# Key norms in an attention kernel: squares taken by feature and summed on TensorE, in place of squares by token summed on VectorE

## The chip, the core and the metric

The kernel runs on one core of a Trainium2 chip. The metric is the device time of one execution in microseconds (us). A core has TensorE (PE, with its weight loads listed as PEld), VectorE (DVE), ScalarE (ACT), GpSimd (POOL) and a DMA-issuing engine (SP). Each runs its own instruction list in order and waits for the others through semaphores.

## The reference

The input `x` has 8 sequences of 1024 tokens with 128 features. The first half is a gated linear attention with 8 heads of 64 features, the second a mixture of experts; both are wrapped in layer norms and residual sums. What the change touches is the norm of the keys:

```python
q = heads(xn @ Wq)
k = heads(xn @ Wk)
v = heads(xn @ Wv)
alpha = jax.nn.sigmoid(heads(xn @ Wa + ba))
knorm = jnp.linalg.norm(k, axis=-1, keepdims=True)
k = k / jnp.maximum(knorm, NORM_EPS)
def step(S, inp):
    q_t, k_t, v_t, a_t = inp
    S = a_t[..., None] * S + k_t[..., None] * v_t[..., None, :]
    o_t = jnp.einsum('bhji,bhj->bhi', S, q_t)
    return (S, o_t)
```

So for each token and head the squares of the 64 features of `k` are summed, bounded below by 1e-24, and the power -0.5 of it is needed.

## The kernel before, in words

The 8192 tokens are 16 groups of 512 (four tiles of 128 tokens). The attention half works in phases `ph`; each phase has 16 steps, and each engine's list is written out step by step. In phase `ph` the group `ph` has its eight levels of small products (`level`, L436: level `l = step // 2`, half `c = step % 2` of the head pairs, 128 matmuls of 64 rows for levels 0 to 5, each with a weight load; 64 and 32 matmuls for levels 6 and 7). VectorE follows with `merge` (L694, L701) and `update` (L716). A level of TensorE needs the merge and the update of the level before it.

Between the levels TensorE runs "items": projections, transposes and the like. `PLAN` (L36 to L53) lists the items of each step, with the offset of their group: `t`, `a`, `q`, `k` of the coming group (+1) in steps 7 to 14, `v` and `n` of the group itself, `r` and `kv` and `w`/`f` of the group before. All items but `w` and `f` write one of two PSUM banks `PJ[i % 2]` in turn, where `i` is the item's place in the whole list. An item therefore waits until the bank's last user, item `i - 2`, was read: by ScalarE if its kind is in `EVACUATED` (semaphore `evac`), by VectorE if it is in `TAKEN` (semaphore `took`).

The norms before: item `n` (steps 0, 1, 4 and 5 of the group's own phase) multiplies 128 tokens with all of `Wk`, with the tokens on the partitions, in three matmuls of 512 columns (`split3`, L249 to L251). That computes the keys a second time, since item `k` has them by feature. ScalarE squares the bank into `KSQ` (L469), VectorE sums over each head's 64 columns (`sum_squares`, L625) and bounds the sums (`bound_norms`, L629), and GpSimd takes the power (`key_norms`, L519 with the output RN) at step 5. `scale_values` (steps 7 and 8) multiplies the values with RN.

At the end of a phase, step 15, VectorE has `update` of level 7 and then `ffn_normed` of the group before (four `tensor_scalar`, L604 with the output XH, really the buffer XH2). GpSimd has at step 13 `gated_queries` twice (L560), after the seven products of gates (L556) at step 11 and `ffn_roots` (L519). ScalarE copies the keys out of their banks (L463) at steps 13 and 14 and places large diagonals (`place_large`, L491) at steps 12 to 15.

Of the kernel before, what the change touches and what calls it, by code (L numbers as in the profile page):

```python
# [7 lines left out]
ALU = mybir.AluOpType  # L8
ACT = mybir.ActivationFunctionType
AX = mybir.AxisListType  # L10
# [4 lines left out]
NT = 4  # L15
# [20 lines left out]
PLAN = [  # L36
# [15 lines left out]
    [],  # L52
]  # L53
PHASES = range(-1, NG + 2)
EVACUATED = ("t", "a", "k", "q", "n", "r", "x", "l")
TAKEN = ("v", "kv", "o")
banked = [(kind, ph + off, n) for ph in PHASES for step in PLAN for kind, off, n in step
# [23 lines left out]
class AttentionSems:  # L81

    def __init__(self, sem):
        self.link = sem("link")
        self.item = sem("item")
        self.evac = sem("evac")
        self.took = sem("took")
        self.lev = sem("lev")
        self.merged = sem("merged")
        self.placed = sem("placed")  # L90
        self.upd = sem("upd")
        self.o_done = sem("o_done")
        self.ot = sem("ot")
        self.squared = sem("squared")
        self.summed = sem("summed")
        self.n2 = sem("n2")
        self.rn = sem("rn")
        self.tt = sem("tt")
        self.qa = sem("qa")
        self.state = sem("state")  # L100
        self.var_in = sem("var_in")
        self.rs_in = sem("rs_in")
        self.ratio = sem("ratio")
        self.ratio_mid = sem("ratio_mid")
        self.xhat = sem("xhat")
        self.xtmp = sem("xtmp")
        self.xh = sem("xh")
        self.xl = sem("xl")
        self.var_out = sem("var_out")
        self.rs_out = sem("rs_out")  # L110
        self.normed = sem("normed")
        self.x_added = sem("x_added")
        self.var_ffn = sem("var_ffn")
        self.rs_ffn = sem("rs_ffn")
        self.xh2 = sem("xh2")
        self.w_high = sem("w_high")
        self.w_low = sem("w_low")
        self.half = sem("half")
        self.zeroed = sem("zeroed")
# [92 lines left out]
def build(nc, x, Wq, Wk, Wv, Wa, ba, Wo, gamma, beta, gate_w, w_gate, w_up, w_down, sw_gate, sw_up, sw_down,  # L212
# [4 lines left out]
    with top:  # L217
# [36 lines left out]
        with att:  # L254
# [22 lines left out]
            V = sbuf(att, "V", [P, NT, H * DH])  # L277
            KSQ = sbuf(att, "KSQ", [P, 2, GT])
            N2 = sbuf(att, "N2", [P, NT, H])
            RN = sbuf(att, "RN", [P, NT, H])  # L280
# [22 lines left out]
            with nc.Block() as block:  # L303
# [22 lines left out]
                def _(pe):  # L326
                    def item(kind, g, n):
# [9 lines left out]
                        if kind in "kqa":  # L337
# [3 lines left out]
                            last = split3(bank[:, :], WH[:, w, cols], WL[:, w, cols], XH[:, x, :], XL[:, x, :])  # L341
                        elif kind in "nv":
                            w, toks = {"n": 1, "v": 2}[kind], slice(n * P, (n + 1) * P)
                            pe.wait_ge(s.xl, g + 1)
                            last = split3(bank[:, :], XH[:, x, toks], XL[:, x, toks], WH[:, w, :], WL[:, w, :])
                        elif kind == "t":
# [105 lines left out]
                def _(act):  # L452
                    def item(kind, g, n):
# [10 lines left out]
                        elif kind == "q":  # L464
                            last = nc.scalar.activation(Q0[:, n, :], bank[:, :], ACT.Copy)  # L465
                        elif kind == "n":
                            if g * NT + n >= 2:
                                act.wait_ge(s.summed, g * NT + n - 1)
                            last = nc.scalar.activation(KSQ[:, n % 2, :], bank[:, :], ACT.Square)  # L469
                        elif kind == "r":  # L470
# [16 lines left out]
                    def place_large(g, c, l):  # L487
# [5 lines left out]
                        last.then_inc(s.placed, 1)  # L493

                    def take_outputs(g, p):
                        act.wait_ge(s.o_done, g * NP_ + p + 1)
                        nc.scalar.activation(OT[:, p, :], OB[p % 2][:, :], ACT.Copy).then_inc(s.ot, 1)  # L497
# [5 lines left out]
                    for ph in PHASES:  # L503
                        for step in range(2 * NL):
# [3 lines left out]
                            for kind, g, n in items_of(ph, step):  # L508
                                if kind in EVACUATED:
                                    item(kind, g, n)  # L510
                                elif kind == "f":
                                    take_outputs(g, n)
                            if 0 <= ph < NG and step in (10, 11):
                                place_small(ph, step % 2)

                @block.gpsimd
                def _(pool):
# [11 lines left out]
                    def key_norms(g):  # L529
                        pool.wait_ge(s.n2, g + 1)  # L530
                        power(RN[:, :, :].rearrange("p t h -> p (t h)"), N2[:, :, :].rearrange("p t h -> p (t h)"), NT * H, s.rn)
# [29 lines left out]

                    nc.gpsimd.memset(HALF[:, :], -0.5).then_inc(s.half, 1)
                    nc.gpsimd.memset(AT[:, :, :, :], 0.0).then_inc(s.zeroed, 1)
                    pool.wait_ge(s.half, 1)
                    pool.wait_ge(s.w_high, 1)
                    nc.gpsimd.tensor_tensor(WL[:, 0:2, :], RAW[:, 0:2, :], WH[:, 0:2, :].bitcast(F32), ALU.subtract).then_inc(s.w_low, 1)
                    for ph in PHASES:
                        for step in range(2 * NL):
                            has = lambda off: 0 <= ph + off < NG
                            if step == 4 and has(1):  # L570
                                input_roots(ph + 1)
                            elif step == 5 and has(0):
                                key_norms(ph)
# [17 lines left out]
                def _(v):  # L591
# [28 lines left out]

                    def sum_squares(g, n):
                        v.wait_ge(s.evac, EVAC["n", g, n])
                        if n == 0 and g:
                            v.wait_ge(s.rn, g)
                        nc.vector.tensor_reduce(N2[:, n, :], KSQ[:, n % 2, :].rearrange("p (h d) -> p h d", d=DH), AX.X, ALU.add).then_inc(s.summed, 1)  # L625

                    def bound_norms(g):
                        v.wait_ge(s.summed, (g + 1) * NT)
                        nc.vector.tensor_scalar(N2[:, :, :], N2[:, :, :], NORM_EPS ** 2, None, ALU.max).then_inc(s.n2, 1)  # L629

# [73 lines left out]
                    def update(g, c, l):  # L704

                        sz = SIZE[l]
                        if l > 5:
                            v.wait_ge(s.lev, g * 16 + l * 2 + c + 1)
# [13 lines left out]
                    for ph in PHASES:  # L722
                        for step in range(2 * NL):
# [7 lines left out]
                            if step in (0, 1) and has(0):  # L731
                                sum_squares(ph, step)
                            if step in (2, 3) and has(-1):
                                states(ph - 1, step - 2)
                            if step == 4 and has(1):
                                input_statistics(ph + 1)
                            if step in (4, 5) and has(0):
                                sum_squares(ph, step - 2)
                            if step == 5 and has(0):
                                bound_norms(ph)  # L740
                            if step == 6 and has(1):
# [10 lines left out]
                            if step == 15 and has(-1):  # L752
                                ffn_normed(ph - 1)


# [404 lines left out]
```

## Time and profile before

| | us |
|---|---|
| median of 3 runs | 1820.63 (1814.95 to 1825.86) |
| the profiled execution | 1818.18 |
| its span, from the first to the last instruction | 1816.4 |
| attention half, up to about | 1176 |
| one phase of it | about 70 |
| PE busy | 1537.1 (85%) |
| DVE busy | 1208.0 (67%) |
| ACT busy | 694.9 (38%) |
| POOL busy | 706.5 (39%) |

A busy share is an average over two halves with different limits, so the table does not say what a phase waits for. That is read from the order of the instructions within one phase. A row of the timeline gives start, length, engine, line, what is written from what, how many instructions were merged into the row, and in brackets the idle time before it with what ended it. "issue" there means that the engine waited for nothing that the profile shows.

### The profile page before, as it was taken

The page shows a single profiled execution, that of the slowest core. Times are in us where ns is not written, and L with a number is a line of the kernel's source. Part 1 is how long each engine was busy: PE and PEld are TensorE (multiplying, and loading weights), DVE is VectorE, ACT ScalarE, POOL GpSimd, SP SyncE. Part 2 cuts the span into 40 slices and gives each one's busy share as a digit, 9 for nine tenths or more (in the row PEclk, how much of TensorE's full clock was granted, in tenths as well). Part 3 has the DMA queues.
Part 4 walks back from the last instruction along what each step waited for, and adds up shares of the span by engine and source line. Part 5 has one row for each costly group of instructions (what it writes and reads, how often), then busy time and mean ns, then how long its engine had stood idle before and what let it go on. Part 6 is the DMA issues. An engine that isn't in the chain of part 4 may idle for free. (4 is left out here: it accounts for less than half of the span.)

```text
span 1816.4 us, 77013 instructions
## 1 busy us (share of the span) xinstructions
PE 1537.1 (85%) x34768; PEld 1166.9 (64%) x34768; DVE 1208.0 (67%) x2710; ACT 694.9 (38%) x1145; POOL 706.5 (39%) x506
## 2 busy tenths in 40 slices
PE   4778878887877887878888777579999999999998
PEld 3566666666766766766666666556666666666665
DVE  1556666566666566556655665477888887888875
ACT  3414424324334234144243342334444444444443
POOL 4413423333243244134332431144455444454444
PEclk9788988889999989988888898689999999999999
DMA  6000000000000000000000000000000000000000
GB/s 172 4 4 4 4 5 4 4 4 4 5 4 4 4 4 3 4 3 4 4 4 4 4 4 4 23 1 7 6 6 12 6 6 6 6 6 12 6 6 12
DMA packets 18947, 17.44 MB, mean 10 GB/s; under 512 B 2672, under 2 KB 16080, under 8 KB 18656
## 3 DMA queue, kind: packets, MB, share of 16 engines
q1 hardware_dynamic: 18656, 12.92, 2.5%
q8 instruction: 261, 4.28, 1.0%
q14 instruction: 30, 0.25, 0.0%
HBM read 8.72 MB, written 4.19 MB: 7 GB/s over the span
## 5 line engine op out<-in xcount | busy, mean ns | idle before, releaser
L1018 POOL TENSOR_TENSOR HGL<-HG,HGH 128x512 fp32r<-128x512 f32 x192 | 248.8, 1299 | 298.6 <-ACT HGH L1003 298.0
L436 PE MATMUL L<-KQ 64*32 64x16 f32 x23552 | 285.2, 195 | 90.9 <-issue 87.6
L436 PEld LDWEIGHTS L<-KQ 64*32 64x32 f32 x23552 | 253.7, 112 | 167.3 <-issue 156.4
L716 DVE TENSOR_TENSOR KQ<-KQ,TT 128x1024 f32<-128x1024 f32 x192 | 266.3, 1387 | 65.6 <-PE L L436 64.3
L519 POOL TENSOR_TENSOR RS<-VE,HALF 128x4 f32<-128x4 f32 (+1 forms) x48 | 60.6, 1262 | 535.9 <-DVE VE L615 324.9
L701 DVE COPY_PREDICATED DIAG<-MASK,L 128x256 f32<-128x256 uint32 x160 | 88.6, 554 | 202.2 <-PE L L436 199.0
L998 ACT ACTIVATE SG<-G 128x512 f32<-128x512 f32 x224 | 134.0, 598 | 191.5 <-PE G L251 190.0
L1044 DVE TENSOR_TENSOR TU<-SG,U 128x512 f32<-128x512 f32 x176 | 120.3, 683 | 86.5 <-PE C L958 81.7
L1003 ACT ACTIVATE HGH<-HG 128x512 fp32r<-128x512 f32 x192 | 120.7, 629 | 86.7 <-DVE HG L1046 84.5
L249 PE MATMUL PJ<-XH,WL 128*128 128x512 f32 x192 | 93.5, 487 | 37.5 <-ACT Q L465 30.6
L1046 DVE TENSOR_TENSOR HG<-TU,C 128x512 f32<-128x512 f32 x176 | 120.9, 687 | 6.1
L519 POOL TENSOR_TENSOR RN<-N,HALF 128x32 f32<-128x32 f32 x16 | 86.8, 5428 | 89.4 <-DVE N L629 89.4
L461 ACT ACTIVATE AL<-PJ,BA 128x512 f32<-128x512 f32 x64 | 44.0, 688 | 200.4 <-PE PJ L251 200.1
L249 PE MATMUL G<-MXH,GUL 128*128 128x512 f32 x224 | 95.3, 425 | 10.3 <-PEq L936 7.7
L497 ACT ACTIVATE OT<-OB 128x512 f32<-128x512 f32 x64 | 38.3, 598 | 166.5 <-PE OB L401 165.9
L469 ACT ACTIVATE KSQ<-PJ 128x512 f32<-128x512 f32 x64 | 38.2, 597 | 161.4 <-PE PJ L251 161.4
L560 POOL TENSOR_TENSOR KQ<-Q,AL 128x1024 f32<-128x1024 f32 x32 | 90.6, 2851 | 0.0
L970 PE MATMUL Y<-HGH,WDL 128*128 128x512 f32 x192 | 90.5, 471 | 0.0
L251 PE MATMUL U<-MXH,GUH 128*128 128x512 f32 x224 | 89.2, 398 | 0.0
L251 PE MATMUL G<-MXH,GUH 128*128 128x512 f32 x224 | 88.9, 397 | 0.0
L250 PE MATMUL G<-MXL,GUH 128*128 128x512 f32 x224 | 88.4, 395 | 0.0
L249 PE MATMUL U<-MXH,GUL 128*128 128x512 f32 x224 | 88.4, 394 | 0.0
(136 smaller groups left out, 3291.2 us busy)
## 6 DMA issues: line engine op xcount, KB each, us to landing
out<-X SPq DMA_DIRECT2D x16, 256.0 KB, 2.3
GUR<-in_L_ffn_w_gate SPq DMA_DIRECT2D x1, 704.0 KB, 17.7
GUR<-in_L_ffn_w_up SPq DMA_DIRECT2D x1, 704.0 KB, 5.6
WD<-in_L_ffn_w_down SPq DMA_DIRECT2D x1, 704.0 KB, 4.8
MASK<-const_masks SPq DMA_DIRECT2D x1, 320.0 KB, 4.1
X<-in_L_attn_x SPq DMA_DIRECT2D x1, 256.0 KB, 2.8
OT<-in_L_attn_Wq SPq DMA_DIRECT2D x1, 256.0 KB, 3.0
OT<-in_L_attn_Wk SPq DMA_DIRECT2D x1, 256.0 KB, 3.8
```

Source lines behind the costliest of these rows:

```text
L249: nc.tensor.matmul(out, wl, xh, start=True, stop=False)
L251: return nc.tensor.matmul(out, wh, xh, start=False, stop=True)
L436: last = nc.tensor.matmul(L[b:b + wide, 2 * c + h, n * many:(n + 1) * many], k, q, start=True, stop=True)
L519: nc.gpsimd.tensor_tensor(out, base, HALF[:, 0:n], ALU.pow).then_inc(made, 1)
L560: nc.gpsimd.tensor_tensor(KQ[:, g % 2, 0, pairs_of(c), :], Q0[:, pairs_of(c), :], AL[:, pairs_of(c), :], ALU.mult).then_inc(s.qa, 1)
L716: nc.vector.tensor_tensor(kq, kq, gates, ALU.mult).then_inc(s.upd, 1)
L970: nc.tensor.matmul(out, WDL[:, f, :], HGH[:, f % (LAG + 1), :], start=(f == 0), stop=False)
L998: nc.scalar.activation(SG[0:rows, f % 2, :], G[f % 2][0:rows, :], ACT.Silu).then_inc(s.silu_done, 1)
L1003: nc.scalar.activation(HGH[:, (f - 1) % (LAG + 1), :], HG[:, (f - 1) % (LAG + 1), :], ACT.Copy).then_inc(s.hgh_done, 1)
L1018: nc.gpsimd.tensor_tensor(HGL[:, f % (LAG + 1), :], HG[:, f % (LAG + 1), :], HGH[:, f % (LAG + 1), :].bitcast(F32), ALU.subtract).then_inc ...
L1044: nc.vector.tensor_tensor(TU[:, f % 2, :], SG[:, f % 2, :], U[f % 2][:, :], ALU.mult).then_inc(s.tu_done, 1)
L1046: nc.vector.tensor_tensor(HG[:, f % (LAG + 1), :], TU[:, f % 2, :], C[f % 2][:, :], ALU.mult).then_inc(s.hg_done, 1)
```

## The change

The keys by feature are already in `KQ[:, g % 2, 1, n, :]` after item `k`. ScalarE now squares these (`square_keys`), and item `n` becomes four matmuls, one for each tile of tokens, with the squares as weights and a constant two-column matrix `HEADS` (ones in rows 0 to 63 of column 0 and in rows 64 to 127 of column 1) as the moving operand. Each gives the sums of two heads for 128 tokens: 8 columns in a bank for one `n`. VectorE reads these 8 columns from the bank, with the bound in the same instruction (`bound_norms`). `sum_squares` goes. In `PLAN`, `n` 0 and 1 move to step 15 of the phase before, `n` 2 and 3 to steps 0 and 1; `key_norms` moves from step 5 to step 2. The kind `n` changes from `EVACUATED` to `TAKEN`.

```diff
 PLAN = [
-    [("n", 0, 0)],
-    [("n", 0, 1), ("r", -1, 0), ("r", -1, 1)],
+    [("n", 0, 2)],
+    [("n", 0, 3), ("r", -1, 0), ("r", -1, 1)],
...
-    [("f", -1, 0), ("f", -1, 1), ("n", 0, 2)],
-    [("w", -1, 2), ("w", -1, 3), ("n", 0, 3), ("l", -2, 0)],
+    [("f", -1, 0), ("f", -1, 1)],
+    [("w", -1, 2), ("w", -1, 3), ("l", -2, 0)],
...
-    [],
+    [("n", 1, 0), ("n", 1, 1)],
 ]
-EVACUATED = ("t", "a", "k", "q", "n", "r", "x", "l")
-TAKEN = ("v", "kv", "o")
+EVACUATED = ("t", "a", "k", "q", "r", "x", "l")
+TAKEN = ("v", "kv", "o", "n")
...
+                        elif kind == "n":
+                            pe.wait_ge(s.half, 4)
+                            pe.wait_ge(s.squared, g * NP_ + n + 1)
+                            for t in range(NT):
+                                last = nc.tensor.matmul(bank[:, 2 * t:2 * t + 2], KSQ[:, n % 2, t * P:(t + 1) * P], HEADS[:, :], start=True, stop=True)
...
-                        elif kind == "n":
-                            if g * NT + n >= 2:
-                                act.wait_ge(s.summed, g * NT + n - 1)
-                            last = nc.scalar.activation(KSQ[:, n % 2, :], bank[:, :], ACT.Square)
...
+                    def square_keys(g, n):
+
+                        if g * NP_ + n >= 2:
+                            before = (g, n - 2) if n >= 2 else (g - 1, n + 2)
+                            act.wait_ge(s.item, ITEM["n", before[0], before[1]] + 1)
+                        act.wait_ge(s.evac, EVAC["k", g, n])
+                        nc.scalar.activation(KSQ[:, n % 2, :], KQ[:, g % 2, 1, n, :], ACT.Square).then_inc(s.squared, 1)
...
+                            if 0 <= ph + 1 < NG and step in (13, 15):
+                                square_keys(ph + 1, step - 13)
+                                square_keys(ph + 1, step - 12)
...
-                    def sum_squares(g, n):
-                        v.wait_ge(s.evac, EVAC["n", g, n])
+                    def bound_norms(g, n):
+                        v.wait_ge(s.item, ITEM["n", g, n] + 1)
                         if n == 0 and g:
                             v.wait_ge(s.rn, g)
-                        nc.vector.tensor_reduce(N2[:, n, :], KSQ[:, n % 2, :].rearrange("p (h d) -> p h d", d=DH), AX.X, ALU.add).then_inc(s.summed, 1)
-
-                    def bound_norms(g):
-                        v.wait_ge(s.summed, (g + 1) * NT)
-                        nc.vector.tensor_scalar(N2[:, :, :], N2[:, :, :], NORM_EPS ** 2, None, ALU.max).then_inc(s.n2, 1)
+                        bank = PJ[ITEM["n", g, n] % 2]
+                        nc.vector.tensor_scalar(N2[:, :, 2 * n:2 * n + 2], bank[:, 0:2 * NT].rearrange("p (t h) -> p t h", h=2),
+                                                NORM_EPS ** 2, None, ALU.max).then_inc(s.took, 1)
...
+                        if l == 1:
+                            v.wait_ge(s.squared, g * NP_ + 2 * c + 2)
...
                             if step in (0, 1) and has(0):
-                                sum_squares(ph, step)
+                                bound_norms(ph, step + 2)
...
-                            if step in (4, 5) and has(0):
-                                sum_squares(ph, step - 2)
-                            if step == 5 and has(0):
-                                bound_norms(ph)
...
                             if step == 15 and has(-1):
                                 ffn_normed(ph - 1)
+                            if step == 15 and has(1):
+                                bound_norms(ph + 1, 0)
+                                bound_norms(ph + 1, 1)
```

On GpSimd, three small fills of `HEADS` stand at the start ahead of the fill of `AT`, and `key_norms` waits for `took` of the last `n`.

## Rows read from the trace of the kernel before

**Rows 1.** The page: busy time by engine, and the queue that loads instructions.
```profile
PE 1537.1 (85%) x34768; PEld 1166.9 (64%) x34768; DVE 1208.0 (67%) x2710; ACT 694.9 (38%) x1145; POOL 706.5 (39%) x506
...
q8 instruction: 261, 4.28, 1.0%
```

**Rows 2.** Windows: length, busy time (instructions) of PE, PEld, DVE, ACT, POOL, granted clock, DMA.
```profile
513.00:583.00 70.00, 56.31 (x2026) 45.75 (x2025) 45.85 (x97) 24.64 (x41) 24.81 (x17) 0.93 0.02 4
...
1176.00:1816.00 640.00, 609.87 (x2352) 405.70 (x2352) 514.06 (x1220) 282.29 (x470) 301.75 (x227) 0.98 0.03 8
```

**Rows 3.** Waits: who waited for whom, total us, times, longest.
```profile
PEld L L436 <- issue: 184.9, 281, 2.4
```

**Rows 4.** Timeline across one end of a phase, PE, POOL and DVE.
```profile
505.27 1.15 PE L436 MATMUL L<-KQ 64*64 64x64 f32 x32
506.35 1.29 PE L436 MATMUL L<-Q,KQ 64*32 64x32 f32 x128
507.24 5.02 POOL L560 TENSOR_TENSOR KQ<-Q,AL 128x1024 f32<-128x1024 f32 x2
507.57 0.50 PE L249 MATMUL PJ<-WH,XL 128*128 128x512 f32 x1
507.61 5.25 DVE L604 TENSOR_SCALAR XH<-X,MV,RS 128x128 f32<-128x128 f32 x4
508.46 0.27 PE L436 MATMUL L<-Q,KQ 64*32 64x32 f32 x10
512.77 0.68 DVE L694 TENSOR_TENSOR DIAG<-L,SAME 128x512 f32<-128x512 f32 x1
513.62 1.23 PE L436 MATMUL L<-KQ 64*32 64x16 f32 x125
```

**Rows 5.** Timeline near the end of the attention half: the same four instructions.
```profile
1140.00 1.11 DVE L604 TENSOR_SCALAR XH<-X,MV,RS 128x128 f32<-128x128 f32 x4
```

**Rows 6.** Groups by shape: busy us, mean ns, idle time before and its cause.
```profile
L469 ACT ACTIVATE KSQ<-PJ 128x512 f32<-128x512 f32 x64 | 38.2, 597 | 161.4 <-PE PJ L251 161.4
...
L625 DVE TENSOR_REDUCE N<-KSQ 128x8 f32<-128x512 f32 x64 | 43.5, 679 | 52.9 <-ACT KSQ L469 52.9
...
L629 DVE TENSOR_SCALAR N<-N 128x32 f32<-128x32 f32 x16 | 2.9, 182 | 0.6
```

**Rows 7.** Timeline: weight loads of eight small matmuls, at full and at half clock.
```profile
1036.84 1.09 PEld L377 LDWEIGHTS PJ<-GW,XT 128*128 128x128 f32 x8
...
1172.72 1.78 PEld L377 LDWEIGHTS PJ<-GW,XT 128*128 128x128 f32 x8 [1.15 <-issue]
```

**Rows 8.** Timeline, PE alone: three stalls at issue, one after the other.
```profile
578.77 1.26 PE L436 MATMUL L<-Q,KQ 64*32 64x32 f32 x125 [0.71 <-issue]
...
582.36 0.39 PE L251 MATMUL PJ<-WH,XH 128*128 128x512 f32 x1 [1.67 <-issue]
...
586.93 0.30 PE L436 MATMUL L<-KQ 64*32 64x16 f32 x8 [1.76 <-issue]
```

**Rows 9.** Timeline: the first of the 14 phase ends that have `ffn_normed`.
```profile
155.93 1.15 PE L436 MATMUL L<-KQ 64*64 64x64 f32 x32
160.09 3.14 DVE L604 TENSOR_SCALAR XH<-X,MV,RS 128x128 f32<-128x128 f32 x4
165.05 1.26 PE L436 MATMUL L<-KQ 64*32 64x16 f32 x128
169.22 0.55 PE L355 MATMUL PJ<-ident,KQ 128*128 128x128 f32 x3
```

**Rows 10.** Timeline: the last of these 14 phase ends.
```profile
1074.94 1.15 PE L436 MATMUL L<-KQ 64*64 64x64 f32 x32
1079.41 3.14 DVE L604 TENSOR_SCALAR XH<-X,MV,RS 128x128 f32<-128x128 f32 x4
1083.27 0.90 PE L436 MATMUL L<-KQ 64*32 64x16 f32 x85
1086.35 0.66 PE L355 MATMUL PJ<-ident,KQ 128*128 128x128 f32 x4
```

**Rows 11.** Timeline: four transposes at half clock.
```profile
518.90 1.09 PE L355 MATMUL PJ<-ident,KQ 128*128 128x128 f32 x4
```

More of the change, by code:

```diff
@@ L94, in __init__ @@
         self.squared = sem("squared")
-        self.summed = sem("summed")
-        self.n2 = sem("n2")
         self.rn = sem("rn")
@@ L278, in build @@
             KSQ = sbuf(att, "KSQ", [P, 2, GT])
+            HEADS = sbuf(att, "HEADS", [P, 2])
             N2 = sbuf(att, "N2", [P, NT, H])
@@ L341, in item @@
                             last = split3(bank[:, :], WH[:, w, cols], WL[:, w, cols], XH[:, x, :], XL[:, x, :])
-                        elif kind in "nv":
-                            w, toks = {"n": 1, "v": 2}[kind], slice(n * P, (n + 1) * P)
+                        elif kind == "v":
+                            toks = slice(n * P, (n + 1) * P)
                             pe.wait_ge(s.xl, g + 1)
-                            last = split3(bank[:, :], XH[:, x, toks], XL[:, x, toks], WH[:, w, :], WL[:, w, :])
+                            last = split3(bank[:, :], XH[:, x, toks], XL[:, x, toks], WH[:, 2, :], WL[:, 2, :])
+                        elif kind == "n":
[3 more added lines that the diff above has]
+                                last = nc.tensor.matmul(bank[:, 2 * t:2 * t + 2], KSQ[:, n % 2, t * P:(t + 1) * P], HEADS[:, :], start=True, stop=True)
                         elif kind == "t":
@@ L529, in key_norms @@
                     def key_norms(g):
-                        pool.wait_ge(s.n2, g + 1)
+                        pool.wait_ge(s.took, TOOK["n", g, NP_ - 1])
                         power(RN[:, :, :].rearrange("p t h -> p (t h)"), N2[:, :, :].rearrange("p t h -> p (t h)"), NT * H, s.rn)
@@ L562, in _ @@
                     nc.gpsimd.memset(HALF[:, :], -0.5).then_inc(s.half, 1)
+                    pool.wait_ge(s.half, 1)
+                    nc.gpsimd.memset(HEADS[:, :], 0.0).then_inc(s.half, 1)
+                    for h in range(2):
+                        pool.wait_ge(s.half, 2 + h)
+                        nc.gpsimd.memset(HEADS[rows(h), h:h + 1], 1.0).then_inc(s.half, 1)
+                    pool.wait_ge(s.half, 4)
                     nc.gpsimd.memset(AT[:, :, :, :], 0.0).then_inc(s.zeroed, 1)
-                    pool.wait_ge(s.half, 1)
+                    pool.wait_ge(s.zeroed, 1)
                     pool.wait_ge(s.w_high, 1)
@@ L571, in _ @@
                                 input_roots(ph + 1)
-                            elif step == 5 and has(0):
+                            elif step == 2 and has(0):
                                 key_norms(ph)
```

## The prediction

> **What bounds the kernel now.** The page comes first: PE is busy for 85% of the span, DVE for 67% [rows 1]. The windows then split this. The half after 1176 us has no work of the change; its 640 us stay. The attention half consists of phases of about 70 us, in each of which PE is busy for some 56 us and DVE for 46 [rows 2]. So DVE has a third of a phase to spare, and an instruction taken from it gains nothing by itself. PE's own waits come next: the largest of the attention half is "issue", 184.9 us over 281 stalls [rows 3]. Its pattern is seen where three stalls follow each other, at 578.77, 582.36 and 586.93 us [rows 8]: in between lie about 128 matmuls each, with as many weight loads, so 256 instructions, and the starts are 3.59 and 4.57 us apart. The instruction queue moved 4.28 MB in 261 packets, 16 KB each [rows 1]. 128 matmuls of a level take 1.2 us when nothing stalls (506.35 to 507.57 [rows 4]). I read this as: instructions arrive in blocks of 256, one block ahead, and no block follows its predecessor in under about 3.6 us. A phase has some 2026 matmuls [rows 2], 15.8 blocks, so 57 of its 70 us are the least that this supply allows. PE is bound partly by its own work, partly by this supply.
>
> [...]
>
> Last I read the end of a phase in order of time [rows 4]. PE runs level 7 of half 1 (505.27), level 0 of half 0 (506.35), the old n 0 (507.57), level 0 of half 1 (508.46), the old n 1 and the transposes r, and reaches level 1 at 513.62. During this DVE sits in ffn_normed, from 507.61 to 512.86, and only then merges level 0 (512.77). So DVE is late here, and level 1 just meets it. The four tensor_scalar took 5.25 us beside GpSimd's two gated_queries (507.24 to 512.26); at 1140.00 they took 1.11 us [rows 5]. They end when GpSimd's second product has ended, so their end is set by GpSimd's chain, which the change leaves alone. [...]
>
> **What is removed.** On DVE 64 reductions of 679 ns, 43.5 us, and 16 bounds of 182 ns, 2.9 us [rows 6]. On PE 64 items of three 512-column matmuls; one holds PE for 0.89 us (507.57 to 508.46 [rows 4]), 3.6 us in a phase. ScalarE's 64 squares of 597 ns [rows 6] are not removed but moved, and read SBUF instead of a bank.
>
> **What is added.** On PE 64 items of four matmuls. The nearest row is the item of the same form with 8 moving columns: four matmuls show as eight instructions whose weight loads take 1.09 us, at half clock 1.78 us [rows 7]. I take 1.1 us, since the weight loads set it and not the columns: 4.4 us in a phase, 0.8 more than before, and 20 more matmuls, 0.16 of a block. Below it could be no less than eight of the 10 ns steps of a level (1.2 us for 128 [rows 4]), 0.1 us; above it is 1.8. On DVE 64 small bounds out of a bank; the bound of 32 columns took 182 ns [rows 6], I take 0.2 us, bounded by 0.1 and the 0.68 of a full bank. DVE is lighter by 33 us in all, or 2.1 us in a phase, which by the first part is worth nothing as such. The fills at the start lie beside the loading of the weights: nothing, or half a microsecond without it. key_norms at step 2 instead of 5 finds GpSimd idle, and RN is ready earlier than scale_values wants it: nothing; should it push input_roots at step 4, its cost would be below 1 us.
>
> **What is moved, and the new wait.** ScalarE's squares of n 0 and 1 stand before place_large and the copies of k 2 and 3, so these are 1.2 us later, and PE's n 0, which needs the bank of k 2, starts some 0.35 us late. That is hidden by what follows. n 2 at step 0 takes the bank of n 0. This bank is released no longer by ScalarE but by DVE, in bound_norms, and this stands on DVE behind ffn_normed. Behind the waiting n 2 on PE are queued level 0 of half 1, n 3, r 0, r 1 and level 1, on which everything in the next phase hangs. Before, all but the last of these ran while DVE sat in ffn_normed.
>
> Its price, counted from the start of level 7 of half 1. There are 14 phase ends with an ffn_normed and a coming group; the first and the last are [rows 9] and [rows 10]. ffn_normed ends at 7.3 us (163.23 - 155.93) in the first, 7.6 in the last, 6.98 in the mean of the 14. Level 1 starts at 9.12 in the first, 8.33 in the last, 8.77 in the mean. After the change PE has finished level 7 (1.1), n 0 and n 1 (0.35 + 2.2) and level 0 of half 0 (1.2) at 4.9 us. n 2 can start at 6.98 + 0.2 (bound) + 0.1 (hand-over) = 7.3: a wait of 2.4 us. Then follow n 2 (1.1), level 0 of half 1 (1.2), n 3 (1.1) and eight transposes with a hand-over (2 x 0.66 [rows 10] and 0.1): level 1 starts at 12.1, which is 3.4 us later than now.
>
> Some of this comes back. Between level 1 and the transpose r 2 PE loses time to issue now: the mean of the 14 ends is 13.33 - 8.77 = 4.56 us (4.17 and 3.08 in the first and last [rows 9, 10]), while level 1 and kv take 2.4 us without a stall. Having waited, PE has a block in hand. Since blocks of 128 matmuls still need 3.6 us each, I leave 0.8 us of stalls: r 2 then starts at 12.1 + 2.4 + 0.8 = 15.3 against 13.33, 2.0 us later. Steps 4 and 5 lose two old items of 0.89 us. Where the supply of blocks sets the pace that gives nothing, elsewhere 1.8 us; I take a third, 0.6. So a phase end costs 2.0 - 0.6 = 1.4 us, 14 of them 20 us, and the first two groups, without ffn_normed, 0.5 us each for the longer items: +21 us. The profiled execution took 1818.2 us, 2.4 below the median of the runs shown (1820.6). 1818.2 + 21 = 1839; from the median 1842, which I give.
>
> **The rivals.**
> 1. The wait is paid in full: the supply gives nothing back and steps 4 and 5 give nothing. For it: the stalls fall where blocks end, which need not be behind the wait. Against it: there are stalls of 1 to 2 us in nearly every one of these stretches. 14 x 3.4 + 1 = 49 us: 1870.
> 2. The pause lowers PE's clock. After the stall before 516.78 four transposes took 1.09 us instead of 0.66 [rows 10, 11]. If each pause of 2.4 us is followed by half clock, n 2 and n 3 cost 0.7 more each, the eight transposes 0.9, 2.3 us in a phase end, so 14 x (1.4 + 2.3) + 1 = 53: 1874. Against it: after the stall of 1.67 us before 582.36 the next matmul of 512 columns took 0.39 us, no more than those at full clock [rows 8].
> 3. The supply of blocks hides nearly all: the pause costs no more than the stalls that it replaces, and steps 4 and 5 return their whole 1.8 us: 14 x (3.4 - 1.4 - 1.8) + 1 = 4 us: 1825.
> 4. Faster. The block in hand removes all of the 2.2 us of stalls between level 1 and r 2 and 1 us more before level 2, and steps 4 and 5 give 1.8: 14 x (3.4 - 2.2 - 1 - 1.8) = -22: 1798. It decides from the point at which the relief behind the pause is over 3.4 us in a phase. For it: PE spends 185 us at issue. Against it: 26 more matmuls stand in the stretch, so each block ends earlier.
> 5. The change does not do what it says. The two-column matrix gives the same sums, and no row can change that, so only the form could fail: the small items may take 1.8 us as at half clock; this falls into rival 2.
>
> **How the numbers follow.** The forecast has a chance of 0.45, rival 1 0.14, rival 2 0.11, rival 3 0.18, rival 4 0.12. A measurement of this kernel can tell about 0.5% from no change, which is 9 us. Slower by more than that are the forecast but for its lower edge (0.42) and rivals 1 and 2 (0.25): 0.67. Within it are rival 3 and that edge: 0.21. Faster is rival 4: 0.12. The range runs from 1812, just below rival 3, to 1872, between rivals 1 and 2, and leaves out rival 4 and half of rival 2, less than 0.2.
>
> **What the profile after would show.** Right: a wait of n 2's first matmul of about 2.4 us at each phase end, ended by DVE's bound of N2 that follows XH; level 1 about 3.4 us later behind level 7; items n of 1.1 us; 16 phases longer by 1 to 2 us each; less issue time on PE. Wrong: XH ending before PE arrives at n 2 (then nothing is paid), phases shorter than 70 us, or a granted clock in them below 0.85.

## The result and the profile after

| | before | after |
|---|---|---|
| median | 1821.5 us (4 runs) | 1879.34 us (1874.26 to 1885.22, 4 runs) |
| ratio, 95% interval | | 1.0322 (1.0278 to 1.0365) |
| span of the profiled execution | 1816.4 | 1883.1 |
| granted clock, mean | 0.919 | 0.876 |

The change makes the kernel 58 us slower. 21 us were forecast, with a range up to 1872. A second measurement, in another session, gave 1.0337 (run e6 below). The two profiled executions lie 66.7 us apart and not 58, as the one after is the longest of its four.

The page after, the lines that answer to [rows 1]:

```profile
PE 1593.1 (85%) x35088; PEld 1242.0 (66%) x35088; DVE 1181.8 (63%) x2694; ACT 690.9 (37%) x1145; POOL 708.3 (38%) x509
...
PEclk8788888878879879787798797859999999999999
...
q8 instruction: 263, 4.31, 0.9%
```

DVE lost 26 us of work (33 were forecast), and PE gained 56. The form of the operations that went in and out (groups by shape; compare [rows 6]):

```profile
L349 PE MATMUL PJ<-HEADS,KSQ 128*128 128x2 f32 x512 | 90.3, 302 | 41.7 <-DVE N L643 41.1 <-ACT KQ L467 0.6
...
L643 DVE TENSOR_SCALAR N<-PJ 128x8 f32<-128x8 f32 x64 | 9.2, 160 | 55.9 <-PE PJ L349 55.9
```

46.4 us on DVE have become 9.2. PE now stands idle for 41 us ahead of items n until DVE has written N. The waits give the count:

```profile
PE PJ L349 <- DVE N L643: 41.1, 14, 3.5
```

These are the 14 phase ends with an `ffn_normed`, 2.9 us each; 2.4 had been forecast. The first of them, rows of PE, DVE and POOL in the timeline (compare [rows 9]):

```profile
166.26 1.15 PE L440 MATMUL L<-KQ 64*64 64x64 f32 x32
...
167.34 1.95 PE L349 MATMUL PJ<-HEADS,KSQ 128*128 128x2 f32 x16
167.34 5.63 POOL L571 TENSOR_TENSOR KQ<-Q,AL 128x1024 f32<-128x1024 f32 x2
...
169.21 1.29 PE L440 MATMUL L<-Q,KQ 64*32 64x32 f32 x128
...
170.70 3.13 DVE L621 TENSOR_SCALAR XH<-X,MV,RS 128x128 f32<-128x128 f32 x4
173.75 0.23 DVE L643 TENSOR_SCALAR N<-PJ 128x8 f32<-128x8 f32 x2
...
173.96 1.87 PE L349 MATMUL PJ<-HEADS,KSQ 128*128 128x2 f32 x8 [3.46 <-DVE N L643]
...
175.76 1.55 PE L440 MATMUL L<-Q,KQ 64*32 64x32 f32 x128
...
177.24 1.86 PE L349 MATMUL PJ<-HEADS,KSQ 128*128 128x2 f32 x8
...
180.42 1.45 PE L440 MATMUL L<-KQ 64*32 64x16 f32 x128
```

The order is the one that was forecast: PE has level 0 of half 0 done, XH (the four instructions of `ffn_normed`) ends 0.9 us behind GpSimd's products, the bound of N follows, and n 2 starts 7.7 us after level 7. What differs is behind it. Two items took 1.87 us together ahead of the pause (167.34 to 169.21) and 1.80 us each behind it. Level 1 starts 14.16 us behind level 7 instead of 12.1.

The windows of the 13 whole phases from the first of these ends to the last show more of it. Columns: length, busy time (instructions) of PE, PEld, DVE, ACT, POOL, granted clock, DMA. Before, then after:

```profile
157.00:1076.00 919.00, 748.70 (x26340) 615.54 (x26336) 566.85 (x1207) 330.21 (x546) 324.90 (x221) 0.89 0.02 4
```
```profile
169.20:1135.90 966.70, 789.83 (x26598) 673.81 (x26598) 547.94 (x1195) 326.58 (x546) 328.68 (x222) 0.83 0.02 4
```

A phase grew from 70.7 to 74.4 us, and the granted clock fell from 0.89 to 0.83. Every clock record of the two traces is either 1.00 or 0.50 (82 records before, 92 after); in these windows the records at 0.50, called half clock here, cover 194.6 us before (21%) and 324.3 us after (34%). Windows of 2 us behind another of these ends, in the kernel after:

```profile
542.00:544.00 2.00, 1.83 (x120) 1.70 (x119) 2.00 (x2) 1.17 (x3) 2.00 (x2) 1.00 0.00 0
544.00:546.00 2.00, 0.36 (x15) 0.23 (x15) 2.00 (x1) 0.00 (x0) 2.00 (x1) 0.53 0.00 0
546.00:548.00 2.00, 0.90 (x5) 0.90 (x5) 1.72 (x7) 0.00 (x0) 0.12 (x1) 0.50 0.00 0
548.00:550.00 2.00, 2.00 (x108) 1.98 (x109) 0.17 (x1) 0.00 (x0) 0.00 (x0) 0.50 0.04 8
...
562.00:564.00 2.00, 2.00 (x101) 1.67 (x102) 0.00 (x0) 1.20 (x2) 0.00 (x0) 0.50 0.00 0
564.00:566.00 2.00, 2.00 (x85) 1.96 (x75) 1.41 (x2) 0.00 (x0) 0.00 (x0) 0.85 0.03 8
```

PE pauses in the second and third window, and half clock (a granted clock of 0.50) stays for 20 us (544.14 to 564.62 in the clock records), though PE is busy again from 547. These windows do not say that the pause brings the half clock; e1 and e7 below bear on that.

### The profile page after: what moved, and what is told of

It reads as the page before. It is cut to its first block and busy times, and to the rows that moved or that the text cites. A ratio compares the mean times of both kernels' runs of the same rounds, so it can differ in the third digit from the quotient of the medians.

```text
span 1883.1 us, 77640 instructions
## 1 busy us (share of the span) xinstructions
PE 1593.1 (85%) x35088; PEld 1242.0 (66%) x35088; DVE 1181.8 (63%) x2694; ACT 690.9 (37%) x1145; POOL 708.3 (38%) x509
## 5 line engine op out<-in xcount | busy, mean ns | idle before, releaser
L440 PE MATMUL L<-KQ 64*32 64x16 f32 x23552 | 291.4, 197 | 98.1 <-issue 96.6
L440 PEld LDWEIGHTS L<-KQ 64*32 64x32 f32 x23552 | 258.4, 115 | 172.5 <-issue 164.1
L733 DVE TENSOR_TENSOR KQ<-KQ,TT 128x1024 f32<-128x1024 f32 x192 | 277.7, 1447 | 61.6 <-PE L L440 59.5
L1014 ACT ACTIVATE SG<-G 128x512 f32<-128x512 f32 x224 | 134.2, 599 | 198.9 <-PE G L249 194.6
L349 PE MATMUL PJ<-HEADS,KSQ 128*128 128x2 f32 x512 | 90.3, 302 | 41.7 <-DVE N L643 41.1
L472 ACT ACTIVATE KTOK<-PJ 128x512 f32<-128x512 f32 (+1 forms) x64 | 34.9, 545 | 224.6 <-PE PJ L359 223.6
L349 PEld LDWEIGHTS PJ<-HEADS,KSQ 128*128 128x128 f32 x512 | 86.3, 258 | 45.8 <-DVE N L643 42.7
L986 PE MATMUL Y<-HGH,WDL 128*128 128x512 f32 x192 | 90.8, 473 | 0.0
L571 POOL TENSOR_TENSOR KQ<-Q,AL 128x1024 f32<-128x1024 f32 x32 | 89.5, 2817 | 0.0
```

What stands on the lines that cost most here:

```text
L349: last = nc.tensor.matmul(bank[:, 2 * t:2 * t + 2], KSQ[:, n % 2, t * P:(t + 1) * P], HEADS[:, :], start=True, stop=True)
L440: last = nc.tensor.matmul(L[b:b + wide, 2 * c + h, n * many:(n + 1) * many], k, q, start=True, stop=True)
L733: nc.vector.tensor_tensor(kq, kq, gates, ALU.mult).then_inc(s.upd, 1)
L986: nc.tensor.matmul(out, WDL[:, f, :], HGH[:, f % (LAG + 1), :], start=(f == 0), stop=False)
L1014: nc.scalar.activation(SG[0:rows, f % 2, :], G[f % 2][0:rows, :], ACT.Silu).then_inc(s.silu_done, 1)
```

## The experiments

All ratios are to the kernel before, measured beside each run on the same chip. The kernel before took 1821 to 1843 us in the different sessions, so ratios are compared, not microseconds.

### What the pause is worth, and what makes it

Theory A: the loss is the pause at n 2 with its half clock. Theory B: it is the new items themselves.

**e1, bounds first**

```diff
-                            if step == 15 and has(-1):
-                                ffn_normed(ph - 1)
                             if step == 15 and has(1):
                                 bound_norms(ph + 1, 0)
                                 bound_norms(ph + 1, 1)
+                            if step == 15 and has(-1):
+                                ffn_normed(ph - 1)
```

> Edit: the changed kernel, but at step 15 VectorE's two bound_norms stand ahead of ffn_normed, so that the bank of n 0 is released before it. Theory A (the pause of PE at n 2, and the half clock that follows it, are the loss): the pause goes, the granted clock returns to about 0.92 and the time to within 10 us of the kernel before, 1815 to 1830. Theory B (the new items themselves are the loss, by their 20 more matmuls in a phase and their longer stay on PE): the time stays at 1865 or more, with clock near 0.88.

Measured: 1.0092 (1.0058 to 1.0125), clock 0.881. The wait of PE for N is gone; of it remains, in the group by shape:

```profile
L349 PE MATMUL PJ<-HEADS,KSQ 128*128 128x2 f32 x512 | 85.9, 294 | 3.8 <-DVE N L643 2.1 <-issue 1.0 <-ACT KQ L467 0.6
```

So the order of two calls on VectorE carries 2.3 to 2.5% of the 3.2 to 3.4, some 43 us, about as much as the waiting itself (41 us). Theory A is right in that the pause is the larger part. It is wrong on the clock: it expected 0.92 and the whole loss back, and 0.9% and nearly all of the half clock stay. In the windows of the 13 whole phases and of one phase end (PE starts n 2 at 682.72, after a gap of 0.42 us):

```profile
170.80:1117.60 946.80, 792.15 (x26597) 674.35 (x26596) 548.45 (x1194) 326.49 (x546) 332.80 (x223) 0.84 0.02 4
...
680.00:682.00 2.00, 2.00 (x127) 1.98 (x128) 2.00 (x1) 1.49 (x3) 2.00 (x2) 1.00 0.01 4
682.00:684.00 2.00, 1.58 (x43) 1.47 (x30) 2.00 (x4) 0.00 (x0) 2.00 (x1) 0.79 0.03 8
684.00:686.00 2.00, 2.00 (x130) 1.91 (x131) 2.00 (x5) 0.00 (x0) 0.79 (x1) 0.50 0.04 8
```

The clock falls here too, from 1.00 to 0.50, without the pause. The traces of the runs side by side, as means of the 14 phase ends (the last column over the 13 whole phases; in e3, e7 and e15 the added wide matmuls stand ahead of n):

| | PE idle from level 7 to item n, us | granted clock from n to level 1 | from n to level 1, us | from level 7 to level 1, us | time at half clock in a phase, us |
|---|---|---|---|---|---|
| before (n is n 0) | 0.2 | 0.94 | 6.2 | 8.8 | 15.0 |
| after (n is n 2) | 3.0 | 0.50 | 6.8 | 14.1 | 24.9 |
| e1, bounds first | 0.3 | 0.54 | 7.1 | 11.7 | 23.9 |
| e3, pause filled | 0.4 | 0.86 | 5.1 | 12.7 | 19.7 |
| e7, wide matmuls beside the items | 0.0 | 0.92 | 6.1 | 12.4 | 15.8 |
| e16, wait alone | 4.6 | 0.61 | 6.0 | 13.0 | 19.7 |
| e15, wait alone, filled | 0.9 | 0.95 | 4.9 | 11.6 | 14.4 |

So in e16, which adds only the wait, the pause of 4.6 us alone brought the clock of this stretch from 0.94 to 0.61, but in the changed kernel the half clock is there without it (0.54 in e1). With wide matmuls ahead of the new items it is nearly gone from this stretch (0.92 in e7).

**e2 and e16, the wait alone** (the same kernel, in two sessions on one chip)

```diff
                         elif kind in "nv":
+                            if kind == "n" and n == 0 and g >= 2:
+                                pe.wait_ge(s.xh2, g - 1)
```

> Edit: the kernel before, with one more wait: PE's old item n 0 of group g (g from 2 on) waits until VectorE's ffn_normed at the end of the phase before has ended. Nothing else of the change. Theory A: this alone costs 35 to 60 us, 1855 to 1880, and the granted clock falls from 0.92 to about 0.88. Theory B: it costs under 15 us, since what stands behind the wait was to meet VectorE's lateness anyway.

> Edit: the kernel before with the wait alone, a second time, beside the filled one on the same chip. Both theories: 1.022 to 1.029 as the first time.

Measured: 1.0255 (1.0212 to 1.0298), clock 0.896, and 1.0323 (1.029 to 1.0357), clock 0.898. The second lies above what was expected of it. The wait without any other part of the change costs as much as the change does, or nearly, though its pause is longer: PE is idle for 4.6 us in it, against 3.0 in the changed kernel. The run shows what such a wait can cost, not the share of it in the change; that is read from e1. One phase end of e16:

```profile
530.04 1.15 PE L438 MATMUL L<-KQ 64*64 64x64 f32 x32
...
531.12 1.29 PE L438 MATMUL L<-Q,KQ 64*32 64x32 f32 x128
...
532.38 5.18 DVE L606 TENSOR_SCALAR XH<-X,MV,RS 128x128 f32<-128x128 f32 x4
...
537.65 0.77 PE L249 MATMUL PJ<-WH,XL 128*128 128x512 f32 x1 [5.25 <-issue]
...
538.22 0.63 PE L250 MATMUL PJ<-WL,XH 128*128 128x512 f32 x1
```

The profile calls the idle time "issue", but its end at 537.65 follows XH's end at 537.56: it is the added wait. Behind it the wide matmul of L250 takes 0.63 us at a clock of 0.50; at 1.00 it took 0.40 in the mean of the kernel before.

**e15, the wait alone, with its pause filled**

```diff
                             if kind == "n" and n == 0 and g >= 2:
+                                for _ in range(14):
+                                    nc.tensor.matmul(OB[1][:, :], WH[:, 0, 0:P], XH[:, x, :], start=True, stop=True, skip_group_check=True)
                                 pe.wait_ge(s.xh2, g - 1)
```

> Edit: the kernel before with the wait alone (old item n 0 waits for ffn_normed), and 14 matmuls of 512 columns ahead of that wait, whose results nobody reads: 14 x 0.235 = 3.3 us at full clock, about the length of the pause. If half clock behind the pause is half of its price, 1.010 to 1.018 and the half-clock time in a phase falls from 23 us to under 17; if the waiting is all, 1.023 to 1.030.

Measured: 1.0176 (1.0144 to 1.0208), clock 0.920, on the chip of e16. The same place in this kernel:

```profile
530.58 1.29 PE L440 MATMUL L<-Q,KQ 64*32 64x32 f32 x128
...
531.80 3.48 PE L345 MATMUL OB<-XH,WH 128*128 128x512 f32 x14
532.50 3.20 DVE L608 TENSOR_SCALAR XH<-X,MV,RS 128x128 f32<-128x128 f32 x4
...
535.75 0.50 PE L249 MATMUL PJ<-WH,XL 128*128 128x512 f32 x1 [0.47 <-DVE XH L608]
...
536.09 0.39 PE L250 MATMUL PJ<-WL,XH 128*128 128x512 f32 x1
```

In the 13 whole phases the time at half clock is 14.4 us a phase, against 19.7 in e16: it fell as expected, from a lower start. 196 matmuls that nobody needs make the kernel faster by 1.5%, some 27 us or 1.9 us in each of 14 phase ends. The larger part of that goes with the half clock: in the traces level 1 comes 1.4 us sooner behind level 7 (11.6 against 13.0), 1.1 of them behind the start of n 0, at a clock of 0.95 against 0.61, and the other 0.25 because XH ended sooner. The remaining 32 us, 2.3 in each, are the waiting. Rival 2 had put the half clock behind such a pause at 2.3 us.

**e3, the changed kernel with its pause filled**

```diff
+                        if kind == "n" and n == 2 and g >= 2:
+                            for _ in range(9):
+                                nc.tensor.matmul(OB[1][:, :], WH[:, 0, 0:P], XH[:, x, :], start=True, stop=True, skip_group_check=True)
                         if i >= 2:
```

> Edit: the changed kernel, with nine matmuls of 512 columns on TensorE ahead of the wait of n 2 (g from 2 on), whose results nobody reads. At full clock they take 9 x 0.235 = 2.1 us, less than the pause. Theory A1 (half clock after the pause is a good part of the loss): the clock returns to about 0.91 and the time falls by 20 to 30 us, to 1850 to 1860. Theory A2 (the pause itself is all, the clock costs nothing because the stretch behind it is paced by the supply of instructions): time within 8 us of the changed kernel's 1879, whatever the clock.

Measured: 1.0243 (1.0203 to 1.0282), clock 0.896, against 1.032 to 1.034 unfilled. It gives back 0.8 to 0.9%, some 15 us: less than A1 expected, in the same direction as e15, and more than the 8 us that A2 allowed, though the intervals of the two runs touch. The clock came to 0.896 and not to 0.91. In ten of the 14 phase ends n 2 starts more than 0.2 us behind XH (0.13 in the kernel after), so there the nine matmuls held it up themselves.

**e8, products later**

```diff
                                 if has(1):
+                                    if has(-1):
+                                        pool.wait_ge(s.xh2, ph)
                                     gated_queries(ph + 1, 0)
```

> Edit: the changed kernel, order of VectorE untouched, but GpSimd waits with its two gated_queries (step 13) until ffn_normed of the same phase has ended. If ffn_normed is late only because it runs beside GpSimd's products, its four instructions take 1.1 us instead of 3 to 5, the pause at n 2 goes, and the time is that of the kernel with the bounds first, 1.005 to 1.012 of the kernel before. If it is late by its own length or by its wait for the root, the pause stays and the time is 1.03 or more, since the products come later too.

Measured: 1.0131 (1.0067 to 1.0196), just above the range for a pause that goes and far below the other. One phase end:

```profile
315.23 1.11 DVE L623 TENSOR_SCALAR XH<-X,MV,RS 128x128 f32<-128x128 f32 x4
...
315.84 1.29 PE L440 MATMUL L<-Q,KQ 64*32 64x32 f32 x128
...
316.25 0.23 DVE L645 TENSOR_SCALAR N<-PJ 128x8 f32<-128x8 f32 x2
316.42 4.66 POOL L571 TENSOR_TENSOR KQ<-Q,AL 128x1024 f32<-128x1024 f32 x2 [4.84 <-DVE XH L623]
...
317.06 1.65 PE L349 MATMUL PJ<-HEADS,KSQ 128*128 128x2 f32 x8
```

With GpSimd idle the four instructions take 1.11 us (3.12 to 5.20 in the kernel after), and n 2 finds its bank free. So the pause came from VectorE waiting beside GpSimd's product, as the prediction read it from [rows 4, 5]. With both repairs the time is that of e1:

> Edit: the changed kernel with both repairs: bounds ahead of ffn_normed on VectorE, gated_queries behind it on GpSimd. Theory A and D: each alone had taken the pause away (1.009 and 1.013), so together they give no more than the better one, 1.005 to 1.012. If a rest of the pause was left with either, 0.995 to 1.003.

Measured (e12): 1.0087 (1.0033 to 1.0141). In the kernel before, the same edit as in e8 does nothing, so as far as this edit can tell VectorE's lateness cost it nothing:

> Edit: the kernel before with the one wait that helped the changed kernel: GpSimd's gated_queries (step 13) wait until ffn_normed has ended. Nothing of the change. If VectorE's lateness at a phase end costs the kernel before anything, it gains up to 0.2 us in each of 14 ends plus the merges behind them, 0 to 10 us (ratio 0.995 to 1.000). If the supply of instructions hides it, 1.000; if the later products hold up level 1, 1.005 or more.

Measured (e9): 1.0007 (0.9982 to 1.0031).

### The controls

> Edit: none, the kernel before, for a trace from the same chip as the runs beside it. Both theories: the time of the kernel before on this chip; granted clock 0.91 to 0.92 if the clock of the other kernels is lowered by their own form, near 0.89 if the chip lowers it.

> Edit: none, the changed kernel beside the others on one chip. Both theories: ratio to the kernel before 1.03, about 57 us over it, so that the kernel with the bounds first (19 us over) had taken back some 40 us and the one with the filled pause (45 us over) some 12.

Measured: e5 1825.69 us with clock 0.923; e6 1.0337 (1.0278 to 1.0395), clock 0.875. e5 is a single run. Both ran on one chip, so the clock of 0.92 against 0.88 belongs to the kernel and not to the chip.

### The 0.9% that stay without the pause

**e7, wide matmuls beside the items** (the edit to e1)

```diff
+                            if g >= 2:
+                                for _ in range(3):
+                                    nc.tensor.matmul(OB[1][:, :], WH[:, 0, 0:P], XH[:, x, :], start=True, stop=True, skip_group_check=True)
                             for t in range(NT):
...
```

> Edit: the kernel with the bounds first, with three matmuls of 512 columns ahead of every item n (g from 2 on), whose results nobody reads: the new items plus the columns of the old. Theory C (the 19 us that remain without the pause come from the clock, since the new items move 2 columns where the old moved 1536 and the engine is granted its full clock less often): the clock rises from 0.88 to 0.90 or more and the time stays within 10 us of the kernel without them, although PE has 56 x 0.7 = 39 us more to do. Theory D (the remaining 19 us are PE's longer items and the later keys, not the clock): the time rises by 25 to 40 us, to 1.023 to 1.03 of the kernel before.

Measured: 1.0267 (1.0211 to 1.0323), clock 0.903. By its time theory D is right, and by its clock theory C: the half clock does come with the new items (0.92 from n to level 1 with the wide matmuls, 0.54 without them, in the table above). The run does not tell what the half clock costs, since the added work, 39 us, is larger than the effect; the ratio is 1.75% above that of e1, some 32 us.

**e10, one pass instead of two** (the edit to e1; the fills of `HEADS` change with it)

```diff
-            KSQ = sbuf(att, "KSQ", [P, 2, GT])
-            HEADS = sbuf(att, "HEADS", [P, 2])
+            KSQ = sbuf(att, "KSQ", [P, 2, GT], F32R)
+            HEADS = sbuf(att, "HEADS", [P, 2], F32R)
```

> Edit: the kernel with the bounds first, and KSQ and HEADS in the type in which TensorE needs one instruction and one weight load where fp32 needs two: four matmuls for an item instead of eight. Theory D (the 0.9% left without the pause are PE's longer items): an item falls from 1.1 us to about 0.5, 2.2 us in a phase, and the time to 0.99 to 1.00 of the kernel before. Theory C (it is the half clock that small matmuls bring): the time falls by less than 10 us, to 1.004 to 1.009, with the clock at 0.88 as before the edit.

Measured: 1.0017 (0.9992 to 1.0042), clock 0.892. The items are half as many instructions, 256 matmuls and 256 weight loads against 512 and 512 in e1:

```profile
L349 PE MATMUL PJ<-HEADS,KSQ 128*128 128x2 f32 x256 | 44.3, 285 | 9.7 <-DVE N L643 7.9 <-issue 1.2 <-ACT KQ L467 0.6
```

PE has 42 us less in them, and the kernel is 0.75% or 14 us faster. So most of the 0.9% is the form of the items. The result lies between what theory D and theory C gave, and it does not separate them: the edit takes length and instructions away, and the half clock falls with it, from 23.9 to 19.7 us a phase.

**e14 and e13, other places** (`PLAN` with n at steps 1, 3, 4 and 5, a third buffer of KSQ; in two passes and in one)

```diff
-    [("n", 0, 2)],
-    [("n", 0, 3), ("r", -1, 0), ("r", -1, 1)],
-    [("kv", -1, 0), ("r", -1, 2), ("r", -1, 3), ("x", -2, 0)],
-    [("w", -1, 0), ("w", -1, 1), ("kv", -1, 1)],
-    [("f", -1, 0), ("f", -1, 1)],
-    [("w", -1, 2), ("w", -1, 3), ("l", -2, 0)],
+    [],
+    [("r", -1, 0), ("r", -1, 1), ("n", 0, 0)],
+    [("kv", -1, 0), ("r", -1, 2), ("r", -1, 3), ("x", -2, 0)],
+    [("w", -1, 0), ("w", -1, 1), ("kv", -1, 1), ("n", 0, 1)],
+    [("f", -1, 0), ("f", -1, 1), ("n", 0, 2)],
+    [("w", -1, 2), ("w", -1, 3), ("n", 0, 3), ("l", -2, 0)],
```

> Edit: the same places, but in two passes as the changed kernel has them. If place matters: 0.995 to 1.004. If length matters: 1.007 to 1.012, as with the bounds first.

> Edit: the changed kernel, one pass for the sums (as before), and items n 0 to 3 at steps 1, 3, 4 and 5 of their own phase instead of 15, 15, 0, 1; a third buffer of KSQ, ScalarE's squares at steps 13, 13, 15 and 2, VectorE's bounds at 1, 3, 4 and 5, the power at step 5. No bank is released behind ffn_normed. If place matters (steps 1 to 5 have stalls at issue that hide half a microsecond, step 15 has none), 0.985 to 0.997 of the kernel before, faster than both. If only length matters, as the one-pass kernel before it, 0.998 to 1.004.

Measured: e14 1.0124 (1.0081 to 1.0167), e13 1.005 (1.003 to 1.0069). Two passes against one are again 0.74% apart, and neither is better than e1 and e10 at the places of the change; both lie just above the ranges that were given for "only length matters". So other places gain nothing, and the form of the items again makes the difference. The old places (n at steps 0, 1, 4 and 5) say the same:

> Edit: the changed kernel, but n 0 to 3 at the old steps 0, 1, 4 and 5 of their own phase, with ScalarE's squares 2 and 3 at steps 0 and 1, VectorE's bounds at 0, 1, 4, 5 and the power at step 5. The bank of n 0 is then wanted by r 0, two items later than now, and VectorE releases it behind ffn_normed and one merge (0.7 us). Theory A: a shorter pause of 1 to 2 us in each phase end, 1830 to 1855. Theory B (the form of the items): no difference from the changed kernel, 1870 or more.

Measured (e4): 1.0112 (1.0071 to 1.0154). No version beats the kernel before.

### The supply of instructions

**e11, one block more**

```diff
+                            if kind == "n" and n == 0 and g >= 2:
+                                for _ in range(2):
+                                    for at in range(0, GT, SMALL):
+                                        for h in range(2):
+                                            k = KQ[rows(h), x, 1, 0, at:at + SMALL]
+                                            q = KQ[rows(h), x, 1, 0, at:at + SMALL // 2]
+                                            nc.tensor.matmul(OB[h][at % P:at % P + SMALL, 0:SMALL // 2], k, q, start=True, stop=True, skip_group_check=True)
```

> Edit: the kernel before with 128 more small matmuls (as hardware counts them; 32 rows of weights, 16 columns, the form of a level) ahead of the old item n 0 of 14 groups, 256 instructions each time, whose results nobody reads. A level of 128 takes 1.2 us where nothing stalls. If PE is paced there by the supply of instructions in blocks of 256, at 3.6 us or more each, they cost about 14 x 3.6 = 50 us (1.028). If it is paced by its own work, 14 x 1.2 = 17 us (1.009).

Measured: 1.0264 (1.0215 to 1.0314). 48 us for 14 such insertions are 3.4 us each, where the matmuls by themselves take 1.2. From the start of the first to the start of the last of them it is 3.4 us in the mean of the 14, of which PE stands idle for 2.0. Some of the 48 us can be the clock, which is at half for 22.3 us of a phase against 15.0 before, but the stall stands inside the added matmuls, at full clock in eight of the 14:

```profile
538.09 0.31 PE L349 MATMUL OB<-KQ 64*32 64x16 f32 x14
...
540.34 1.19 PE L349 MATMUL OB<-KQ 64*32 64x16 f32 x112 [1.94 <-issue]
```

The kernel after shows the same rate in its phase 0, where levels follow each other with next to nothing between (PE alone, at a granted clock of 0.50, each gap inside a level and not ahead of it):

```profile
46.05 1.46 PE L440 MATMUL L<-KQ 64*32 64x16 f32 x127 [2.11 <-issue]
...
49.89 1.46 PE L440 MATMUL L<-KQ 64*32 64x16 f32 x128 [2.38 <-issue]
...
53.46 1.46 PE L440 MATMUL L<-KQ 64*32 64x16 f32 x127 [2.10 <-issue]
...
57.30 1.46 PE L440 MATMUL L<-KQ 64*32 64x16 f32 x128 [2.38 <-issue]
```

A level of 1.46 us every 3.6 to 3.8 us. The first step of the prediction, that PE is paced in such stretches by about 3.6 us for 256 instructions and not by the matmuls, is shown. PE stands idle for 2.1 to 2.4 us ahead of each of these rows, and in e11 each insertion cost 3.4 us: in this kernel the cost is paid. That one block lies ready ahead of PE was an estimate; no run shows it.

## Why the prediction was wrong

Its direction and its wait were right; what it put behind the wait was not: +21 us against +58, and the range ended 7 us too low. Point by point:

- **The wait.** PE at n 2 behind `ffn_normed`, in 14 phase ends, released by the bound of N: right. n 2 was to start at 7.3 us after level 7 and does in the mean (7.7 in the first end); the pause was to be 2.4 us and is 2.9, since n 0 and n 1 took 1.87 us and not 0.35 + 2.2. The mean end of `ffn_normed` in the kernel before is 7.05 us in the trace and not 6.98, which changes nothing.
- **What follows the pause.** This is the step that failed. Four pieces (n 2, level 0, n 3, transposes) were priced at full clock, 4.8 us. They took 6.5 us in the first end (173.96 to 180.42) and 6.8 in the mean, at half clock and with PE idle for only 0.1 of it. Over the 13 whole phases the way from level 7 to level 1 is 14.1 us in the mean, 12.1 forecast. That is 2.0 x 14 = 28 us of the 37 that are missing (46 between the two profiled executions). Half clock in these pieces was rival 2, with a chance of 0.11, 2.3 us in a phase end and 1874 as its time. It had the price nearly right, but it named the pause as the cause, and so did not expect what e1 shows: the same pieces at a clock of 0.54 with the pause gone. The row held against it, a matmul at full clock behind a stall of 1.67 us in [rows 8], spoke of pauses only; no row spoke of the clock beside the new items.
- **What comes back between level 1 and level 2.** The way is 13.4 us before and 12.1 after; 1.3 us come back. Up to r 2, for which 1.4 had been forecast, it is 1.1 (4.56 us before, 3.47 after). The size was right, the reason was not: the block in hand after waiting, an estimate that no run shows, cannot be it, as the same way takes 12.0 us in e1, without the pause.
- **Steps 4 and 5.** 0.6 us were to come back. From level 2 of half 0 to level 3 of half 1 it is 14.4 us before and 14.6 after: nothing, 8 us in all. PE is busy for 0.7 us less there and idle for 0.8 more, at a clock of 0.86 against 0.93; how much of this is stalls at issue stays open.
- **The longer items.** At 1.1 us an item was well priced: 0.94 at full clock, 1.8 at half. Without the pause the whole form costs 0.9%, of which one pass takes back 0.75.
- **The first groups.** 1 us was forecast; phase 1 starts at 97.8 us instead of 89.5. No run was made for these 8 us, but the traces narrow them: phase 1 starts at 95.1 with one pass (e10), at 94.8 at the later places (e14) and at 90.8 with both (e13).
- **The second half of the kernel** was to stay as it is, and took 6.6 us more in the profiled executions of after. It starts at half clock in both; before, that lasts 3.2 us from the last gap of PE (1192.5 to 1195.7), after it lasts 18.5 us (1252.6 to 1271.2) although PE has no gap. Windows of after:

```profile
1255.00:1265.00 10.00, 10.00 (x21) 5.87 (x20) 5.46 (x15) 2.24 (x4) 3.59 (x3) 0.50 0.00 0
1265.00:1275.00 10.00, 10.00 (x27) 6.23 (x27) 3.32 (x5) 3.35 (x6) 4.09 (x4) 0.69 0.00 0
1275.00:1285.00 10.00, 10.00 (x38) 6.51 (x37) 7.25 (x20) 4.32 (x8) 4.62 (x4) 1.00 0.01 2
```

  The same 6.6 us appear in e9 and e11, which keep the old items, and not in e4, which has the new ones. So it is not the form of the items. Nor is it the program: e2 and e16 are one kernel, and its second half takes 632.7 us in the trace of e2 and 639.0 in that of e16. What decides it stays open.

Rival 1 gave 1870 from a wait that is paid in full. It is within 10 us of the result, and e1 bears its main point out: 41 us of waiting are taken away and the time falls by some 43, so the waiting was paid in full. What it lacked is the half clock behind the wait. What that half clock costs in the total is not isolated: e1 keeps it and is 0.9%, some 17 us, slower than the kernel before, the longer items included, and e3 gives back 15 us where it takes a part of the half clock away.

## What to carry to other kernels

When a buffer's reader moves to another engine, look at what stands ahead of the read in that engine's list, not at its busy share: DVE was idle for a third of each phase, and the release still came 3 us late. Price what stands behind a new pause of TensorE, and what stands beside new short matmuls, at half clock as well as at full clock: here the clock fell for either reason (from 0.94 to 0.61 in e16, to 0.54 in e1). And in a kernel of many small matmuls count instructions: 256 more cost 3.4 us here. Here the wide matmuls were cheaper than the short ones that replaced them (e1, 0.9% over the kernel before), and put into a pause they were cheaper than none (1.0323 to 1.0176 in e15, 1.032 to 1.0243 in e3).

## What the runs showed of the hardware

- 14 useless matmuls of 512 columns in each of 14 pauses made a kernel faster: 1.0323 to 1.0176 (e16, e15). The clock from n 0 to level 1 is 0.61 behind the pause of 4.6 us in e16, and 0.95 in e15.
- Half clock came without such a pause: PE was idle for 0.3 us ahead of n 2 in the mean of e1, and the clock behind it was 0.54. With three matmuls of 512 columns ahead of each item it was 0.92 (e7).
- Half clock outlasted the pause by far in the kernel after: 20 us in the windows from 544 to 564 with PE idle for 2.7 us at their start, and 18.5 us at the start of the second half with PE busy throughout.
- Four `tensor_scalar` of VectorE took 3.12 to 5.25 us beside GpSimd's products, in the 14 phase ends of the kernels before and after, and 1.11 us without them (e8).
- Where small matmuls follow each other and the profile names no other wait, 256 PE instructions took 3.6 to 3.8 us (phase 0 of the kernel after); the same 256 take 1.46 us there when no stall falls among them.
